# Attention sums of two heads in one PSUM bank, 65 columns each, normalised from PSUM

## What was changed

Each `probs_hi` block is now multiplied twice: with the 65 columns of high parts and ones, and with the 64 columns of low parts, both summed into the same 65 columns. Both heads lie in one bank (4 blocks of 65 columns), and pairs take the two banks by turns. VectorE makes no copies and no addition of parts; it takes reciprocals and multiplies straight from PSUM. TensorE begins a bank once the normalisation of the pair before the last is done.

```diff
-O_COLS = 2 * HD + 1
-V_COLS = O_COLS + 1
+O_COLS = HD + 1
+V_COLS = 2 * HD + 2
...
+        def out_part(p, a, h, first, end):
+            at = (a * NQ + h) * O_COLS
+            return out_b[p % 2][:, at + first:at + end]
...
-            def take_output(p):
-                dve.wait_ge(lo_weighed, p * TILES + TILES)
-                dve.wait_ge(x_added, p + 1)
-                for a in range(2):
-                    dve.tensor_copy(o_parts[:, a, :, :].rearrange("p h n -> p (h n)"),
-                                    out_b[a][:, 0:NQ * O_COLS]).then_inc(out_taken, 1)
-
             def normalise(p):
-                dve.wait_ge(out_taken, 2 * p)
-                dve.reciprocal(inv_sum[:, :, :, :], o_parts[:, :, :, 2 * HD:2 * HD + 1]).then_inc(o_chain, 1)
-                dve.tensor_tensor(o_both[:, :, :, :], o_parts[:, :, :, HD:2 * HD], o_parts[:, :, :, 0:HD],
-                                  ALU.add).then_inc(o_chain, 1)
-                dve.wait_ge(o_chain, 2 * p)
+                parts = out_b[(p - 1) % 2][:, 0:2 * NQ * O_COLS].rearrange("p (a h n) -> p a h n", a=2, h=NQ)
+                dve.wait_ge(lo_weighed, p * TILES)
+                dve.reciprocal(inv_sum[:, :, :, :], parts[:, :, :, HD:O_COLS]).then_inc(o_chain, 1)
+                dve.wait_ge(o_chain, p)
                 dve.wait_ge(x_added, p)
                 for a in range(2):
-                    ins = dve.tensor_tensor(o_norm[:, :, a, :], o_both[:, a, :, :],
+                    ins = dve.tensor_tensor(o_norm[:, :, a, :], parts[:, a, :, 0:HD],
                                             inv_sum[:, a, :, :].broadcast_to([P, NQ, HD]), ALU.mult)
...
             def weigh_hi(p, t, first=False, last=False):
...
+                if t == 0 and p > 1:
+                    pe.wait_ge(o_norm_ready, p - 1)
                 for a in range(2):
-                    if t == 0 and not first:
-                        pe.wait_ge(out_taken, 2 * p - 1 + a)
                     for h in range(NQ):
                         at = a * N + h * P
-                        ins = pe.matmul(out_b[a][:, h * O_COLS:(h + 1) * O_COLS], probs_hi[:, t % PROBS, at:at + P],
-                                        v[:, t, a, 0:O_COLS], start=(t == 0 and h == 0), stop=False)
+                        high = probs_hi[:, t % PROBS, at:at + P]
+                        pe.matmul(out_part(p, a, h, 0, O_COLS), high, v[:, t, a, HD:2 * HD + 1],
+                                  start=(t == 0 and a == 0 and h == 0), stop=False)
+                        ins = pe.matmul(out_part(p, a, h, 0, HD), high, v[:, t, a, 0:HD], start=False, stop=False)
...
             def weigh_lo(p, t, last=False):
...
-                        ins = pe.matmul(out_b[a][:, h * O_COLS + HD:(h + 1) * O_COLS],
-                                        probs_lo[:, t % PROBS, at:at + P], v[:, t, a, HD:O_COLS],
-                                        start=False, stop=(t == TILES - 1 and h == NQ - 1))
+                        ins = pe.matmul(out_part(p, a, h, 0, O_COLS), probs_lo[:, t % PROBS, at:at + P],
+                                        v[:, t, a, HD:2 * HD + 1], start=False,
+                                        stop=(t == TILES - 1 and a == 1 and h == NQ - 1))
```

More of the change, by code:

```diff
@@ L137, in build @@
         neg_max = sb("neg_max", [P, 2 * NQ], F16)
-        o_parts = sb("o_parts", [P, 2, NQ, O_COLS], F32)
         inv_sum = sb("inv_sum", [P, 2, NQ, 1], F32)
-        o_both = sb("o_both", [P, 2, NQ, HD], F32)
         o_norm = sb("o_norm", [P, NQ, 2, HD], F32)
@@ L230, in build @@
         hi_weighed, lo_weighed = sem("hi_weighed"), sem("lo_weighed")
-        out_taken, o_chain = sem("out_taken"), sem("o_chain")
+        o_chain = sem("o_chain")
         o_transposed, o_norm_t_ready = sem("o_transposed"), sem("o_norm_t_ready")
@@ L957, in turn @@
                 values(p + 1, GROUPS - 2)
-                take_output(p)
                 for t in range(HEAD):
@@ L975, in _ @@
                                   ALU.subtract).then_inc(lo_dve_ready, 1)
-            take_output(PAIRS - 1)
             normalise(PAIRS)
```

## The computation

```python
q, k, v = heads(x @ Wq), heads(context @ Wk), heads(context @ Wv)
scores = einsum('bhid,bhjd->bhij', q, k) * scale
attn = softmax(scores, axis=-1)
out = einsum('bhij,bhjd->bhid', attn, v)      # 16 heads, 256 x 4096 times 4096 x 64
return out.transpose(0, 2, 1, 3).reshape(...) @ Wo + bo
```

## The kernel as it stood

| what | value |
|---|---|
| median of three runs | 515.77 us (515.54 to 516.84) |
| profiled execution, its own time / its span | 517.41 us / 515.7 us |
| TensorE busy, share of the span | 494.1 us, 96% |
| VectorE, ScalarE, GpSimd busy | 399.1, 384.0, 340.6 us |
| share of the chain of waits: TensorE, VectorE, ScalarE | 86%, 6%, 2% |
| high products (129 columns) | 1024, 99.5 us busy |
| low products (65 columns) | 1024, 71.0 us busy |
| weight loads on TensorE | 5766, 385.7 us busy |
| copies of the sums (VectorE), 150 to 400 us | 10, 422 ns mean |
| end of the last pair: 34 warming products from | 447.20 us |
| end of the last pair: first transposes of `o_norm` at | 449.27 us |
| granted TensorE clock from 60 us on | 1.00 |

### Profiler output for the unedited kernel

One profiled execution on the slowest core, in us unless ns is written; L12 is line 12 of the kernel. 1 busy time (PEld: TensorE's weight loads), 2 busy tenths in 40 slices (PEclk: granted clock), 3 DMA queues, 4 the chain that ended last, 5 costly groups with the idle time before them and its releaser, 6 DMA issues.

```text
span 515.7 us, 15217 instructions
## 1 busy us (share of the span) xinstructions
PE 494.1 (96%) x5766; PEld 385.7 (75%) x5766; DVE 399.1 (77%) x742; ACT 384.0 (74%) x732; POOL 340.6 (66%) x340
## 2 busy tenths in 40 slices
PE   5797999999999999999999999999999999989997
PEld 5355768976888688868886788678867888866776
DVE  5795688778877887788778886889688848768785
ACT  3695877987788778977897789778977899526511
POOL 5695748985899589958995799579956890000110
PEclk9997999999999999999999999999999999999999
DMA  8947641425033413441344124322432230000000
GB/s 214 226 104 182 179 115 26 94 79 123 22 85 93 110 24 82 106 96 29 77 108 95 42 63 112 91 56 62 101 85 64 62 74 2 2 1 2 1 1 22
DMA packets 29423, 40.15 MB, mean 78 GB/s; under 512 B 4912, under 2 KB 14896, under 8 KB 29360
## 3 DMA queue, kind: packets, MB, share of 16 engines
q1 hardware_dynamic: 29360, 39.25, 31.6%
HBM read 13.79 MB, written 0.26 MB: 27 GB/s over the span
## 4 chain that ended last, share of the span: by engine, by line
PE 86%; DVE 6%; DMA 3%; ACT 2%; SPq 1%; issue 1%; POOL 0%; DVEq 0%; ACTq 0%
PE bank L1188 13%; PE bank L1182 12%; PE bank L1263 12%; PE bank L1279 11%; PE bank L1264 11%; PE bank L1222 10%; PE bank L1289 6%; DMA w_hi<-in_ctx_tail 3%; PE bank L1500 2%; DVE max_part L819 2%; PE bank L1441 1%; PE bank L1508 1%; PE bank L1309 1%; PE bank L1161 1%; PE bank L1451 1%
## 5 line engine op out<-in xcount | busy, mean ns | idle before, releaser
L515 POOL TENSOR_TENSOR probs_lo<-probs,probs_hi 128x512 f16<-128x512 f32 x229 | 267.2, 1182 | 79.0 <-ACT probs_hi L600 76.1
L595 ACT ACTIVATE probs<-bank 128x512 f32<-128x512 f32 x256 | 154.6, 604 | 51.2 <-PE bank L1264 41.4
L819 DVE TENSOR_REDUCE max_part<-bank 128x1 f32<-128x512 f32 x256 | 165.8, 684 | 19.0 <-PE bank L1222 19.0
L600 ACT ACTIVATE probs_hi<-bank 128x512 f16<-128x512 f32 x248 | 149.4, 602 | 0.0
L1263 PE MATMUL bank<-q_both,k_st 128*128 128x256 f16 x512 | 127.1, 275 | 1.9 <-DVE q_both L943 0.6
L1264 PE MATMUL bank<-q_both,k_st 128*128 128x256 f16 x512 | 126.7, 274 | 0.0
L1279 PE MATMUL bank<-v,probs_hi 128*128 128x129 f16 x1024 | 99.5, 221 | 0.4 <-ACT probs_hi L600 0.3
L1222 PE MATMUL bank<-k_hi,q_pad 128*128 128x512 f16 x256 | 96.1, 379 | 1.5 <-ACT k_hi L624 1.2
L1279 PEld LDWEIGHTS bank<-v,probs_hi 128*128 128x128 f16 x1024 | 77.0, 98 | 22.9 <-ACT probs_hi L600 0.5
L1289 PE MATMUL bank<-v,probs_lo 128*128 128x65 f16 x1024 | 71.0, 193 | 0.0
L1264 PEld LDWEIGHTS bank<-q_both,k_st 128*128 128x128 f16 x512 | 50.3, 98 | 16.4
(11 more groups left out here) (198 smaller groups left out, 844.1 us busy)
## 6 DMA issues: line engine op xcount, KB each, us to landing
k_st<-k_hi SPq DMA_DIRECT2D x128, 128.0 KB, 2.3
k_st<-k_lo SPq DMA_DIRECT2D x64, 128.0 KB, 2.3
w_raw<-in_w SPq DMA_DIRECT2D x20, 128.0 KB, 2.8
kv_raw<-in_w_kv SPq DMA_DIRECT2D x9, 256.0 KB, 2.7
w_sb<-in_w SPq DMA_DIRECT2D x1, 1280.0 KB, 8.4
q_raw<-in_w_q SPq DMA_DIRECT2D x9, 128.0 KB, 3.2
probs<-in_ctx_main SPq DMA_DIRECT2D x2, 512.0 KB, 6.7
probs<-in_ctx_tail SPq DMA_DIRECT2D x4, 256.0 KB, 8.3
```

What stands on the lines that cost most here:

```text
L515: pool.tensor_tensor(probs_lo[:, t % PROBS, :], probs[:, t % PROBS, :], probs_hi[:, t % PROBS, :], ALU.subtract).then_inc(lo_ready, 2 if w ...
L595: act.activation(probs[:, t % PROBS, :], score_b[t % 2][:, :], ACT.Exp).then_inc(probs_ready, 1)
L600: act.activation(probs_hi[:, t % PROBS, :], score_b[t % 2][:, :], ACT.Exp).then_inc(hi_ready, 1)
L819: dve.tensor_reduce(max_part[:, j % 4, j // 4:j // 4 + 1], banks[j % len(banks)][:, :], AX_X, ALU.max).then_inc(max_taken, 1)
```

## Expected

The prediction took TensorE to set the pace through the pair loop. It summed 515.8 us + 1.8 for split products - 0.2 in the tail = 517.4 us, and predicted 517.5 us, 8 times in 10 between 515.7 and 519.5.

## On the chip

New time over old: 1.0106, so slower.

The changed kernel takes 520.41 us against 515.74 us, 4.7 us slower by the medians. The ratio over all runs is 1.0106, with an interval of 1.0084 to 1.0127, which makes 5.5 us. The forecast was 517.5 us, between 515.7 and 519.5.

The account below looks back on a forecast made before the run.

Parts of the forecast that it names:

- TensorE's queue sets the end, so only its length or a wait in it counts: Pair loop: the chain of waits puts 86% of the span on TensorE, whose mid-pair products stand without a gap.
- A split high product costs 10 ns a step, 1.8 us in all: TensorE's high products: about 60 ns split for 57.5, 2.6 us over 256 steps, of which some 1.8 us shows.
- hidden at the turn: TensorE pauses for ScalarE between pairs: some ten of 32 steps hide the added cost, leaving seven pairs of 22 steps.
- Twelve short products in a row might lose more each, and the time be 519 us or more: TensorE's step: twelve short products with loads might each lose more than four do, giving 519 us or more; no separate chance.
- TensorE doesn't wait for the copies, so their end gives nothing: Start of a pair's products: both copies end at 208.03 us, before the first product needing the banks at 208.62.
- VectorE gains some 1.5 us a pair "where it isn't the limit": VectorE in each pair: the removed work frees some 1.5 us, but VectorE isn't the limit there, so it brings little.
- a VectorE that comes sooner as a way to no slowdown: At the turns: pauses and VectorE reaching other work sooner swallow the 1.8 us, giving 515.5 us; chance within 0.3%: 0.44.
- At most 0.2 us comes back in the tail: Tail: transposes at 449.27 us stand behind 34 warming products, through by about 449.1, so at most 0.2 us is saved.

## Afterwards

### Why the prediction was wrong

The slowdown, 4.7 us by the medians, has two causes; by the periods from pair to pair they are worth 3.5 and 2.0 us (0.59 and 0.34 us at each of six turns). The larger is a new wait at the turn from pair to pair: the work removed from VectorE shifted GpSimd's subtractions (`probs` less `probs_hi`) against kv_hi, with which VectorE makes the high part of the next pair's value weights. kv_hi then waited for almost a whole subtraction (1.24 us instead of 0.28) and held up VectorE's addition of the projected output, for which TensorE waits. With that addition put ahead of kv_hi, the changed kernel's pair period fell from 53.36 to 52.77 us and its time from 520.4 to 517.6 us. With the removed VectorE work put back and all else as changed, it took 517.1 us. The smaller cause is the split product: with it alone the kernel before took 517.8 us, and the pair period rose by 0.34 us.

Point by point:

- **TensorE's queue sets the end, so only its length or a wait in it counts.** Right. All of the loss is found there, 0.34 us of products and 0.59 us around the pause in each pair.
- **A split high product costs 10 ns a step, 1.8 us in all.** Right in kind, somewhat too small. It costs 13.5 ns a step (243 ns for eight products against 230 for four). Three kernels with split products and no pause stood above the kernel before by 0.38% (VectorE's work put back), 0.44% (the addition put ahead of kv_hi) and 0.55% (the split products alone): 2.0 to 2.8 us, where the forecast was 1.8 us, less 0.2 in the tail. Part is hidden at the turn as said: 0.34 of 0.43 us a pair shows, which is some 25 of 32 steps where 22 were forecast. The rounded starts (0.23 and 0.12 us) were too coarse for a difference of 2.5 ns; a mean over many steps was to be had.
- **Twelve short products in a row might lose more each, and the time be 519 us or more.** They take 30.4 ns each instead of 30, but that is in the 2.0 us above. That 520.4 us lies beyond 519 has another cause, the wait.
- **TensorE doesn't wait for the copies, so their end gives nothing.** Right: both copies had ended 0.59 us before the bank was needed.
- **VectorE gains some 1.5 us a pair "where it isn't the limit".** This step failed: the gain was booked as neutral or good, and it cost 3.5 us. What followed from it wasn't looked at: VectorE's operations beside GpSimd had slowed GpSimd (nine subtractions took 10.94 us with the work put back, and 5.72 + 4.74 = 10.46 us in the changed kernel). Without them GpSimd ran ahead of ScalarE, rested 0.32 us, and its instructions began at other moments. The forecast had named a VectorE that comes sooner as a way to no slowdown; it was the reverse. kv_hi arrived 0.08 us behind the start of a subtraction, and 0.51 us opened ahead of the query product, with the slower start of the query products 0.59 us a turn, 3.5 us over six turns.
- **At most 0.2 us comes back in the tail.** Right: from the first of the last low products to the transposes it is 2.69 us before and 2.51 us after, 0.18 us less.

The rows of kv_lo, which VectorE makes right behind kv_hi, would have been a warning: in the kernel before, the same operation takes 0.42 us at 53.32 us, where GpSimd's subtraction ends at 53.40 and none follows at once, and 1.26 us in the median of sixteen, beside one. kv_hi gave no such sign: it took 0.28 us all fourteen times. The Trainium skill, in the page "SBUF — State Buffer", section "Who interferes with whom", says that VectorE in a two-port mode and GpSimd take a shared pair of ports by whole instructions, and that the one which comes second is blocked until the first is done. The traces agree: kv_hi took 1.24 us started 0.08 us into a subtraction, 1.03 us started 0.28 us into one, and 0.28 us started at the change between two.

Why kv_hi met the change between two subtractions so exactly at every turn before (106.40 against 106.41 us) can be read from the traces, though no run tested it alone. In the three kernels that have all of VectorE's work (the one before, the same with split products, the changed one with the work put back), the first of its two multiplications by the reciprocals waits (both take 1.33 us, against 0.49 us in the changed kernel), and the second starts within 0.07 us of a subtraction: 105.15 and 105.21 us in the kernel before. From this common start VectorE comes to kv_hi after some 1.25 us and GpSimd to its next subtraction after 1.20 us. In the changed kernel, and with one copy put back, both engines rest in between for others (VectorE 1.20 and 0.36 us, GpSimd 0.32 and 0.27 us), and kv_hi comes 0.07 to 0.08 us behind the change. What stays open is which of the removed operations is the one that counts; one copy alone isn't.

### What to carry to other kernels

Work taken from an engine off the path can change when its other operations start and when its neighbour's do, and where one waits for the other, the moment decides its length. So look which operation that the bounding engine waits for stands behind a shared one, and put it first: here that reordering was worth 2.8 us in the changed kernel and needed no knowledge of the moments. It was not tried in the kernel before, and the changed kernel stayed slower than that one even so (517.6 against 515.7 us). And a row whose shortest and median durations differ by a factor of three (kv_lo here) shows before anything is changed that the engine waits for its neighbour, though the operation beside it that will be hit (kv_hi) may not show it yet.

### What the runs showed of the hardware

- VectorE's kv_hi (128x256, float32 in SBUF to float16) beside GpSimd's subtraction (128x512 from a float32 and a float16 tile in SBUF): 0.28 us when started at the change of GpSimd instructions, 1.24, 1.03 and 0.42 us when started 0.08, 0.28 and 0.89 us later. GpSimd's instruction that follows is the longer one then: 1.29 us behind a kv_hi met at the change, against 1.16 us undisturbed.
- TensorE issues products of 65 and 64 columns with the same weights, each with a load of its own, every 30.4 ns, both summing into the same columns one after the other, at a granted clock of 1.00. The Trainium skill, in "TensorE: Matmul & The Clock Gate", section "Wait — 56ns, not 53.3ns?", gives some 2.5 ns beyond the columns for each product at full clock. By that, an estimate for 64.5 columns in the mean is 26.9 + 2.5 = 29.4 ns. The trace shows 1 ns more, and the trace decides.
- The profile called the changed kernel's wait ahead of the query product "issue". Its cause stood in the code and on VectorE's timeline: the addition ended 0.10 us before the product started (109.15 and 109.25 us), and with the addition put ahead of kv_hi the wait was gone.
